# Second attention: maxima in three bf16 parts, and four moves in the order of its work

### Which function is being tuned?

```
q, k, v = xn @ wq, yn @ wk, yn @ wv                # 16 heads of 32
a = softmax(q @ k.T * 32**-0.5); if causal: a = a * mask   # mask after the softmax
x_out = x + (a @ v) @ li1 + b;  x_out + gelu(ln(x_out) @ li2 + b) @ li3 + b
...
logits = x @ router_w;  top_p, top_i = top_k(softmax(logits), 4)
```

### What was edited?

The maxima (`row_maxima`, TensorE's L853 and L809, ScalarE's L1057). VectorE writes the negated fp32 maximum into columns 0 to 3 of each group of 32, then subtracts from it its own upper 16 bits read as bf16 and writes the rest into columns 4 to 7, and does so once more into columns 8 to 11. TensorE then multiplies the upper halves, read in place with a step of two bf16, by a bf16 identity, where it transposed fp32; ScalarE copies the result into a bf16 tile; and the pick product takes bf16 on both sides, with a constant that selects three rows in place of one.

Order on TensorE: `values_b` right behind `denominators`, ahead of the transposition of `xnS` and of the inputs. Order on ScalarE: `xnT` ahead of `inputs_b`, and `vS` ahead of the router's exponentials. Order on VectorE: `choose` is cut in two; its first part runs between `first_norm` and `second_norm`, the mask stays where the whole was. In the router the conversions of the indices, of the mask and of the destinations go: the comparison reads the uint32 indices, and the reductions (now maxima) write bf16 and uint32 themselves. The tile `ids` of the 8 experts lies in `denT`.

```
+ nm_part = [nm.rearrange("p (g k) -> p g k", g=NG)[:, :, 4*k:4*k + 4] for k in range(3)]
+ nm_up = nm.bitcast(BF16).rearrange("p (k o) -> p k o", o=2)[:, :, 1]
+ nm_upper = [nm_up.rearrange("p (g k) -> p g k", g=NG)[:, :, 4*k:4*k + 4] for k in range(2)]
...
  # score_columns
- last = mm(core[0:T, g, c*P:(c+1)*P], pick[r, c, 0:T], nmT[r, :],
+ last = mm(core[0:T, g, c*P:(c+1)*P], pickb[r, c, 0:T], nm3T[r, :],
...
  # TensorE, half_b: behind denominators(t)
+ if t:
+     if u:
+         pe.wait_ge(s_q, u.n(1, 1))
+     values_b(t)
...
      last.then_inc(s_ht, 1)
- if t:
-     if u:
-         pe.wait_ge(s_q, u.n(1, 1))
-     values_b(t)
...
- tr(m0[:, 0:P], nm[:, :], ident).then_inc(s_nmt, 1)
+ mm(m0[:, 0:P], nm_up, identb[:, :], start=True, stop=True).then_inc(s_nmt, 1)
...
  # ScalarE, half_b
  if t4 and t4.a:
      act.wait_ge(s_xnt, t4.gb(1, 1))
+     if h:
+         act.wait_ge(s_ht, h.n(1, 1))
+     af(xnT[:, :], m0[:, 256:384], ACT.Copy).then_inc(s_xnT, 1)
  if h:
      inputs_b(h)
- if t4 and t4.a:
-     af(xnT[:, :], m0[:, 256:384], ACT.Copy).then_inc(s_xnT, 1)
- af(nmT[:, :], m0[:, 0:P], ACT.Copy).then_inc(s_nmT, 1)
+ af(nm3T[:, :], m0[:, 0:P], ACT.Copy).then_inc(s_nmT, 1)
...
- if t5 and t5.a:
-     act.wait_ge(s_v8, t5.b(1, 1))
-     af(expl[:, :], lg[:, :], ACT.Exp, bias=nv0[:, :], accum_out=esum[:, :])
-     af(e4[:, :], v8[:, 0:TOPK], ACT.Exp, bias=nv0[:, :]).then_inc(s_el, 1)
  if h:
      act.wait_ge(s_vps, h.l(1, 1))
...
      af(vS[0:h.T, h.slot, :], dbank[0:h.T, :], ACT.Copy).then_inc(s_v, 1)
+ if t5 and t5.a:
+     act.wait_ge(s_v8, t5.b(1, 1))
+     af(expl[:, :], lg[:, :], ACT.Exp, bias=nv0[:, :], accum_out=esum[:, :])
+     af(e4[:, :], v8[:, 0:TOPK], ACT.Exp, bias=nv0[:, :]).then_inc(s_el, 1)
...
  # VectorE: choose, masks
- copy(i8f[:, :], i8[:, 0:TOPK])
- after()
  v_.tensor_tensor(oh4, iota64, i8[:, 0:TOPK], ALU.is_equal)        # was i8f
+ def masks(v):
+     after()
+     v_.tensor_reduce(mask_b[:, :], oh4.rearrange("p k e -> p e k"), AX.X, ALU.max)
- v_.tensor_reduce(mask_f[:, :], oh4.rearrange("p k e -> p e k"), AX.X, ALU.add)
- after()
- copy(mask_b[:, :], mask_f[:, :]).then_inc(s_mask, 1)
...
  # VectorE: row_maxima
- v_.tensor_reduce(nm[...][:, :, 0:4], core..., AX.X, ALU.max, negate=True).then_inc(s_nm, 1)
+ v_.tensor_reduce(nm_part[0], core..., AX.X, ALU.max, negate=True)
+ after()
+ v_.tensor_tensor(nm_part[1], nm_part[0], nm_upper[0], ALU.subtract)
+ after()
+ v_.tensor_tensor(nm_part[2], nm_part[1], nm_upper[1], ALU.subtract).then_inc(s_nm, 1)
...
  # VectorE, half_b
  if h2: first_norm(h2)
+ if t5 and t5.a: choose(t5)
  if t6 and t6.a: destinations(t6)
  if h2: second_norm(h2)
...
- if t5 and t5.a: choose(t5)
+ if t5 and t5.a: masks(t5)
```

More of the change, by code:

```diff
@@ L187, in build_program @@
         RC = 8
-        ids = sb("ids", [P, TILES0], I32)
+        ids = denT[:, 0:TILES0].bitcast(I32)
         xg = qT[:, :, :].rearrange("p a (b d) -> p (a b) d", d=P)
@@ L210, in build_program @@
         nmT = rdx[:, P:2 * P]
+        nm_part = [nm.rearrange("p (g k) -> p g k", g=NG)[:, :, 4 * k:4 * k + 4] for k in range(3)]
+        nm_up = nm.bitcast(BF16).rearrange("p (k o) -> p k o", o=2)[:, :, 1]
+        nm_upper = [nm_up.rearrange("p (g k) -> p g k", g=NG)[:, :, 4 * k:4 * k + 4] for k in range(2)]
+        nm3T = sb("nm3T", [P, P], BF16)
+        pickb = sb("pickb", [P, 4, P], BF16)
+        identb = sb("identb", [P, P], BF16)
         list1 = kbd[:, 0, 0:2 * E1].rearrange("p (e c) -> p e c", c=2)
@@ L808, in score_columns @@
                         r = slice(32 * g, 32 * g + 32)
-                        last = mm(core[0:T, g, c * P:(c + 1) * P], pick[r, c, 0:T], nmT[r, :],
+                        last = mm(core[0:T, g, c * P:(c + 1) * P], pickb[r, c, 0:T], nm3T[r, :],
                                   start=False, stop=(c == 3), skip_group_check=True)
@@ L1346, in _ @@
             dve.wait_ge(s_const, 48)
+            copy(pickb[:, :, :], pick)
+            copy(identb[:, :], ident)
             copy(ltri[:, :], xx[:, :]).then_inc(s_made, 1)
@@ L1618, in choose @@
                 after()
-                copy(i8f[:, :], i8[:, 0:TOPK])
+                v_.tensor_tensor(oh4[:, :, :], iota64.unsqueeze(1).to_broadcast([P, TOPK, E1]),
+                                 i8[:, 0:TOPK].unsqueeze(2).to_broadcast([P, TOPK, E1]), ALU.is_equal)
+            def masks(v):
                 after()
-                v_.tensor_tensor(oh4[:, :, :], iota64.unsqueeze(1).to_broadcast([P, TOPK, E1]),
-                                 i8f[:, :].unsqueeze(2).to_broadcast([P, TOPK, E1]), ALU.is_equal)
-                after()
-                v_.tensor_reduce(mask_f[:, :], oh4[:, :, :].rearrange("p k e -> p e k"), AX.X, ALU.add)
-                after()
-                copy(mask_b[:, :], mask_f[:, :]).then_inc(s_mask, 1)
+                v_.tensor_reduce(mask_b[:, :], oh4[:, :, :].rearrange("p k e -> p e k"), AX.X, ALU.max)\
+                    .then_inc(s_mask, 1)
             def positions(v):
@@ L1635, in positions @@
                 v_.scalar_tensor_tensor(posw[:, :], pos[:, :], float(E1), iota64, ALU.mult, ALU.add)
-                v_.scalar_tensor_tensor(over[:, :], pos[:, :], float(CAP), mask_f[:, :],
+                v_.scalar_tensor_tensor(over[:, :], pos[:, :], float(CAP), mask_b[:, :],
                                         ALU.is_ge, ALU.mult).then_inc(s_pos, 1)
@@ L1652, in destinations @@
                                         ALU.mult, ALU.mult)
-                v_.tensor_reduce(dest_f[:, :], oh4s[:, :, :], AX.X, ALU.add)
+                v_.tensor_reduce(dest[:, s, :], oh4s[:, :, :], AX.X, ALU.max)
                 v_.tensor_scalar(pay_i[:, s, :, 0], pay_i[:, s, :, 0], 2.0 * P * TOPK, None, ALU.add)
-                v_.tensor_scalar(pay[:, s, :, 1], e4[:, :], rsum[:, :], None, ALU.mult)
-                after()
-                copy(dest[:, s, :], dest_f[:, :]).then_inc(s_dest, 1)
+                v_.tensor_scalar(pay[:, s, :, 1], e4[:, :], rsum[:, :], None, ALU.mult).then_inc(s_dest, 1)
             def row_maxima(u):
@@ L1662, in row_maxima @@
                 dve.wait_ge(s_score, u.l(1, 1))
-                v_.tensor_reduce(nm[:, :].rearrange("p (g k) -> p g k", g=NG)[:, :, 0:4],
-                                 core[:, :, 0:4 * T].rearrange("p g (c t) -> p g c t", c=4),
-                                 AX.X, ALU.max, negate=True).then_inc(s_nm, 1)
+                v_.tensor_reduce(nm_part[0], core[:, :, 0:4 * T].rearrange("p g (c t) -> p g c t", c=4),
+                                 AX.X, ALU.max, negate=True)
+                after()
+                v_.tensor_tensor(nm_part[1], nm_part[0], nm_upper[0], ALU.subtract)
+                after()
+                v_.tensor_tensor(nm_part[2], nm_part[1], nm_upper[1], ALU.subtract).then_inc(s_nm, 1)
             def half_b(at):
@@ L1702, in half_b @@
                     first_norm(h2)
+                if t5 and t5.a:
+                    choose(t5)
                 if t6 and t6.a:
@@ L1712, in half_b @@
                 if t5 and t5.a:
-                    choose(t5)
+                    masks(t5)
                 if t:
@@ L1817, in constants @@
     for k in range(4):
-        c[p % 32 == k, 318 + 128 * k:318 + 128 * k + 128] = 1.0
+        c[(p % 32 < 12) & (p % 4 == k), 318 + 128 * k:318 + 128 * k + 128] = 1.0
     for g in range(4):
```

### What did one profiled run look like?

One profiled execution on the slowest core, in us unless ns is written; L12 is line 12 of the kernel. 1 busy time (PEld: TensorE's weight loads), 2 busy tenths in 40 slices (PEclk: granted clock), 3 DMA queues, 4 the chain that ended last, 5 costly groups with the idle time before them and its releaser, 6 DMA issues. The chain is left out here.

```text
span 2691.0 us, 91904 instructions
## 1 busy us (share of the span) xinstructions
PE 2365.1 (88%) x33576; PEld 1821.1 (68%) x33576; DVE 2012.4 (75%) x6291; ACT 1605.7 (60%) x3346; POOL 1558.9 (58%) x2518
## 2 busy tenths in 40 slices
PE   6888888858768999999999999999999999975766
PEld 5666666647666777777777777777777777753544
DVE  4788888866454788888888888888888888754449
ACT  4556555624434777777777777777777777751110
POOL 1223333337753566666766676676667666646767
PEclk9999999979888999999999999999999999975555
DMA  6223111112110011100000000000000000001128
GB/s 138 65 65 104 50 41 43 42 29 52 42 36 5 7 40 40 38 8 9 9 6 9 8 8 6 8 8 8 7 8 9 8 6 8 5 5 32 48 89 264
DMA packets 129310, 95.31 MB, mean 35 GB/s; under 512 B 42367, under 2 KB 111697, under 8 KB 128482
## 3 DMA queue, kind: packets, MB, share of 16 engines
q1 hardware_dynamic: 109922, 72.53, 9.9%
q0 software_dynamic: 18944, 16.91, 2.4%
HBM read 51.59 MB, written 39.03 MB: 34 GB/s over the span
## 5 line engine op out<-in xcount | busy, mean ns | idle before, releaser
L1227 POOL DMA_INDIRECT list_d<-pay,dest x256 | 268.4, 1048 | 150.0 <-DVE dest L1328 79.6
L1128 POOL TENSOR_SCALAR st_h<-st_h 128x1 f32<-128x1 f32 x192 | 43.8, 228 | 505.0 <-DVE st_h L1334 496.9
L1663 DVE TENSOR_REDUCE rdx<-core 128x16 f32<-128x1920 f32 (+1 forms) x128 | 282.9, 2210 | 54.9 <-PE core L771 54.9
L1071 ACT ACTIVATE kbd<-core 128x1024 f32<-128x1024 f32 (+1 forms) x256 | 245.9, 1012 | 12.2 <-PE core L809 12.2
L804 PE MATMUL core<-qT,pTm 32*128 32x128 f32 (+1 forms) x4096 | 220.7, 285 | 0.4 <-ACT rdx L1057 0.4
L809 PE MATMUL core<-rdx,cst 32*128 32x128 f32 (+1 forms) x4096 | 207.9, 273 | 0.0
L771 PEld LDWEIGHTS core<-pTm,qT 32*128 32x128 f32 x4096 | 125.8, 186 | 98.2 <-issue 95.2
L804 PEld LDWEIGHTS core<-qT,pTm 32*128 32x128 f32 (+1 forms) x4096 | 162.4, 185 | 19.0 <-issue 10.5
L1088 ACT ACT_TABLE_LOAD x128 | 164.2, 1283 | 2.3
L809 PEld LDWEIGHTS core<-rdx,cst 32*128 32x128 f32 (+1 forms) x4096 | 163.6, 186 | 0.0
L1066 ACT ACT_TABLE_LOAD x124 | 159.1, 1283 | 2.2
(11 more groups left out here) (240 smaller groups left out, 7021.6 us busy)
## 6 DMA issues: line engine op xcount, KB each, us to landing
c_d<-zeros SPq DMA_DIRECT2D x64, 256.0 KB
big<-c_d SPq DMA_DIRECT2D x64, 256.0 KB, 3.5
xn_d<-xnS SPq DMA_DIRECT2D x128, 64.0 KB
big<-in_w SPq DMA_DIRECT2D x3, 2048.0 KB, 8.9
yb<-y_d SPq DMA_DIRECT2D x64, 64.0 KB, 1.9
list_d<-pay,dest POOLq DMA_INDIRECT x256, 2.2
out<-big SPq DMA_DIRECT2D x64, 64.0 KB
big<-in_w1T SPq DMA_DIRECT2D x4, 512.0 KB, 4.8
```

The lines of the kernel that those rows point to most:

```text
L1071: af(pTb[0:u.T, 2 * k:2 * k + 2, :], core[0:u.T, 2 * k:2 * k + 2, :], ACT.Exp, scale=SCALE).then_inc(s_pexp, 1)
L1227: g_.indirect_dma_start(out=list1_d, out_offset=bass.IndirectOffsetOnAxis(ap=dest[:, v.bs, k:k + 1], axis=0), in_=pay[:, v.bs, k, :], in_o ...
L1663: v_.tensor_reduce(nm[:, :].rearrange("p (g k) -> p g k", g=NG)[:, :, 0:4], core[:, :, 0:4 * T].rearrange("p g (c t) -> p g c t", c=4), AX ...
```

### What were the times without the change?

| | |
|---|---|
| median of the runs shown | 2693.37 us |
| profiled execution | 2692.71 us, span 2691.0 us |
| granted TensorE clock, mean of the span | 0.926 |
| busy: PE, PEld, DVE, ACT, POOL | 2365.1, 1821.1, 2012.4, 1605.7, 1558.9 us |
| instructions PE, DVE, ACT, POOL | 33576, 6291, 3346, 2518 |

### What was predicted before the run?

VectorE's then TensorE's work in series bounds a pair of halves in the second attention: 24.31 us, to become 15.50 + 7.66 = 23.16. 61 x 1.15 = 70, plus 3: 2692.7 - 73, about 2620 us; range 2600 to 2640.

### Did it help?

Run time went down by 2.9%.

The changed kernel takes 2612.25 us (median; 2610.31 to 2618.3), the kernel before 2693.72 beside it: ratio 0.9706, 95% interval 0.9688 to 0.9725, 81 us faster. 2620 was forecast. The profiled execution took 2610.31 us (span 2608.6), 82.4 less than the one before.

The account below looks back on a forecast made before the run.

Parts of the forecast that it names:

- The chain of a pair: Second attention, two halves (a=0, a=1): VectorE's work, then TensorE's, in series; 24.31 us, to become 23.16.
- VectorE's piece: From the a=0 row maxima to the end of `denT` of a=1: 16.13 us a pair, to become 15.50.
- Subtractions, 0.50 a half: VectorE, between maxima and `denT`: two added subtractions with drains, 0.25 us each, 1.00 a pair.
- the bound of 0.42 for a subtraction: VectorE: upper price in us of one subtraction, if mixed types cost what the uint32 cast does.
- Picks, 0.52 a half: TensorE's pick products in bf16 save 0.42 us, the maxima's transposition 0.10, in each half.
- The other 0.10: TensorE: us saved a half as the maxima's fp32 transposition becomes one bf16 product.
- TensorE's piece: From the keys (L757) to the next score rows and the maxima behind them: 8.13 us, to become 7.66.
- Choice between the norms, 1.81 less 0.18: VectorE, a=0 half: choice moved into the wait ahead of `tmp` saves 1.81 us; GpSimd's later root costs 0.18.
- the 0.18 for a slower GpSimd: a=0 half: GpSimd's root comes 0.18 us later because VectorE works through the wait.
- Rival 3: GpSimd is held out while VectorE chooses, so 1.25 us stand ahead of `tmp`: about 2687 us, no change; chance 0.07.
- Values ahead of the transposes: TensorE: value products fill the 0.46 us wait for `zS` in the a=0 half; off the chain, priced 0.
- `vS` ahead of the exponentials, 0: ScalarE: value copy before the router exponentials, which then stand between copy and GELU; price 0, bound 0.3 us.

Follow-up runs that it names:

- the sixth experiment: The changed kernel with the router exponentials ahead of the value copy `vS` again: 2611.82 us, ratio 0.9705 to the kernel before.
- the seventh experiment: The changed kernel with the whole choice back at its old place behind `xnS`, its conversions still gone: 2716.99 us, ratio 1.0106 to the kernel before.

### Why was the prediction right?

**The chain of a pair.** VectorE's piece was to be 15.50 us and is 1526.10 - 1510.75 = 15.35 in the pair shown; TensorE's was to be 7.66 and is 1533.78 - 1526.10 = 7.68. Over 56 pairs VectorE's piece went from 16.30 to 15.70 us in the mean, 0.60 where 0.63 was forecast, and TensorE's from 8.19 to 7.69, 0.50 where 0.52 was. The mean pair fell by 1.12 us, where 1.15 was forecast, and the stage by 72.4, where 73 was. The mechanism is the one predicted; that the pieces come out so closely is in part luck, since in each of them two misses cancel.

**Subtractions, 0.50 a half.** 0.25 each, as priced, where GpSimd leaves them alone. In most pairs it does not leave VectorE alone, and that was not priced (the bound of 0.42 for a subtraction had another reason). In 31 of the 56 pairs the norm of `z3` in the a=0 half takes 0.51 to 0.60 us instead of 0.31, and ends 0.08 us behind an addition of GpSimd each time; in 15 others a subtraction takes 0.27 to 0.49 and ends 0.03 behind one. Only 10 pairs have neither, and the pair shown is one of them. VectorE's piece is 15.60 in the median, 0.25 more than in that pair. A later pair shows it, on VectorE and on GpSimd:

```profile
1608.99 0.57 DVE L1344 TENSOR_SCALAR z<-xo,st 128x128 f32<-128x128 f32 x1
```

```profile
1609.03 0.45 POOL L1254 TENSOR_TENSOR ss<-woT,li3b 128x128 f32<-128x128 f32 x1 [0.20 <-POOL woT L1244]
```

**Picks, 0.52 a half.** The columns and picks went from 2.00 to 1.49 us. That is 0.51 for what was priced at 0.42, and the split inside was wrong: four picks take 0.06 us (1515.89 to 1515.95), half of what I took, but the fp32 group behind them takes 0.28 (1515.95 to 1516.23) instead of 0.22 (1507.51 to 1507.73). The other 0.10, for the transposition of the maxima, did not belong in the sum: the transposition stands ahead of the keys and so outside TensorE's piece, which begins with them. The two misses make up for each other.

**Choice between the norms, 1.81 less 0.18.** `tmp` starts 1.29 us after the statistics in both traces, and GpSimd's root ends 1519.03 - 1517.95 = 1.08 us after them, where it was 1.07; the median over 56 pairs is 1.07 in both. So the 0.18 for a slower GpSimd did not come. This and the 0.25 above, which was not priced, nearly cancel. Rival 3, the choice that does not hide, is excluded by the same row. The Trainium skill, "SBUF — State Buffer", section Who interferes with whom, says that VectorE and GpSimd lock the port pair that they share against each other. The root shows no such hold here; the trace agrees elsewhere, in the subtractions and norms that end 0.03 to 0.08 us behind GpSimd's instruction.

**Values ahead of the transposes, priced at 0 for being off the path.** The order alone is worth nothing, as said. But the statement stops short: with the other two parts in, TensorE would wait for `zS`, and the order keeps 49 us from being lost. The prediction said that it "keeps TensorE ahead" and gave no price for the lack of it.

**`vS` ahead of the exponentials, 0.** Right, by the sixth experiment.

**The parts do not add.** Alone they are +43, -46 and +2 us, some zero in sum; together they are -81. The pair has three limits within 1 us of each other (24.3, 23.7 and 23.6 before): VectorE's piece followed by TensorE's, VectorE's own work, TensorE's own work. The maxima shorten TensorE's work, but alone they lengthen the first of the three, the chain. The choice shortens the chain, but alone it stops at TensorE's own work, which is what the maxima lower. The order matters once both are in.

### What carries over to other kernels?

Where two engines are both near their limits, price an edit in the chain that it will stand in once all edits are made; an edit that is slower or worthless alone can carry part of the gain. Read more than one pair: the one read here is among the ten shortest of 56, because GpSimd happens to miss VectorE in it. A wait for another engine's short answer is a place to put work that is due anyway. A softmax needs no exact maximum: one bf16 part, taken off the whole row alike, was 42 us better than three.

### What did the runs show of the hardware?

Four bf16 products of 32x128 with 128 columns, in separate row groups, take 0.06 us from their start to that of the next fp32 group, about 15 ns each, and that fp32 group takes 0.28 instead of 0.22. VectorE instructions of 0.18 and 0.31 us took up to 0.49 and 0.60 beside a GpSimd addition of two 128x128 tiles, and ended 0.03 to 0.08 us after it, in 46 of 56 pairs of the changed kernel. So a small instruction in VectorE's chain has two prices, by what GpSimd does at that moment. In the seventh experiment TensorE's granted clock fell to 0.50 in 9 of 56 pairs, in a stage whose mean was still 0.98; what sets this off the runs do not show.
